# A scan layer in which four of 32 products du*B go over ScalarE and TensorE

### What is the reference?

```python
hs = silu(conv(hs) + conv_b)
dt_r, Bm, Cm = split(hs @ W_x.T)
dt = softplus(dt_r @ W_dt.T + b_dt)
def step(state, inp):
    dt_t, B_t, C_t, u_t = inp
    dA = exp(dt_t[:, :, None] * A)
    state = dA * state + dt_t[:, :, None] * B_t[:, None, :] * u_t[:, :, None]
    y = einsum('bin,bn->bi', state, C_t)
    return state, y
y = scan(step)(dt, Bm, Cm, hs) + hs * Dp
y = (y * silu(gate)) @ W_out.T
```

### Which lines change?

Four steps (MOVED: 7, 12, 20, 30) get their products du*B in a third way. TensorE transposes du and B so that tokens are on partitions, and ScalarE copies them to SBUF. There B is one number per partition, and ScalarE scales du by it, in four activations for each moved step. TensorE transposes the scaled blocks back into the PSUM banks that the scan reads. The pooled steps become 8, at other places, and VectorE multiplies in 20. The silu of the gate goes from step 5 to step 0, the pieces and their banks are put in another order, the spread of B takes its weights from one column that is broadcast, and two of four blocks of yg lie in sp_e.

```diff
-    PIECES = {g: at for g, at in ([(HS0 + i, (i, 1)) for i in range(4)] + [(CONV0 + i, (4 + 2 * i, 2)) for i in range(4)]
+    PIECES = {g: at for g, at in ([(DU[0][0], (0, 1)), (HS[0], (0, 1)), (DU[0][1], (1, 1))] + [(HS[i], (i, 1)) for i in (1, 2, 3)]
+                                  + [(CONV[i], (4 + 2 * i, 2)) for i in range(3)] + [(DU[1][0], (10, 1)), (CONV[3], (10, 2)), (DU[1][1], (11, 1))]
...
-                                  + [(GATE0 + i, (25 + i, 1)) for i in range(TB)])}
+                                  + [(GATE0 + i, (25 + i, 1)) for i in range(TB)] + [(BT, (29, 1))])}
...
-    POOLED = (2, 5, 9, 12, 16, 18, 21, 23, 25, 28)
-    OWNED = STEPS - len(POOLED)
+    POOLED = (3, 6, 9, 15, 18, 21, 23, 25)
+    MOVED = (7, 12, 20, 30)
+    SCALE_AT = {7: 4, 12: 9, 20: 17, 30: 28}
+    OWNED = STEPS - len(POOLED) - len(MOVED)
...
-    SILU_AT, SILU_GATE_AT, LN_AT, READ_AT = 12, 5, 24, 3
+    SILU_AT, SILU_GATE_AT, LN_AT, READ_AT = 12, 0, 24, 3
...
+            def du_by_tokens(c, p, q, i):
+
+                pe.wait_ge(s_du, c * IB + (2 + 2 * q))
+                for tb in (2 * i, 2 * i + 1):
+                    for j in range(2):
+                        at = (tb % 2) * 2 * P + j * P
+                        mm = nc.tensor.transpose(p_w[:, BANK[DU[q][i]], at:at + P], du[:, p, 2 * q + j, tb * P:(tb + 1) * P], ident_sb[:, :])
+                mm.then_inc(s_wk, 1)
+
+            def b_by_tokens(c):
+
+                R = BCR + RK
+                pe.wait_ge(s_wkf, count(c, XP) + 1)
+                for tb in range(TB):
+                    mm = nc.tensor.transpose(p_w[:, BANK[BT], tb * R:(tb + 1) * R], rest[:, tb * P:(tb + 1) * P], ident_sb[0:R, 0:R])
+                mm.then_inc(s_wk, 1)
...
+            def bu_from_tokens(c, p, k, j):
+
+                if k not in MOVED:
+                    return
+                pe.wait_ge(s_a, c * len(MOVED) + (MOVED.index(k) + 3))
+                wait_slot(pe, c, k, j)
+                for tb in range(TB):
+                    mm = nc.tensor.transpose(p_q[:, slot(p, k, j), tb * P:(tb + 1) * P], du_b[:, tb, j * P:(j + 1) * P], ident_sb[:, :])
+                mm.then_inc(s_bb, 1)
...
-                nc.tensor.matmul(p_q[:, slot(p, k, "spread"), :], pick_sb[:, n, :], parts[:, p, :], start=True, stop=True).then_inc(s_bb, 1)
+                nc.tensor.matmul(p_q[:, slot(p, k, "spread"), :], pick_sb[:, n:n + 1].broadcast_to([P, P]), parts[:, p, :], start=True, stop=True).then_inc(s_bb, 1)
...
                     if k + SPREAD_AHEAD < STEPS:
                         spread(c, p, k + SPREAD_AHEAD)
+                        bu_from_tokens(c, p, k + SPREAD_AHEAD, 0)
                     elif not last:
                         spread(c + 1, 1 - p, k + SPREAD_AHEAD - STEPS)
                     if k >= Y_LAG:
                         add_y(c, p, k - Y_LAG)
                     elif not first:
                         add_y(c + -1, 1 - p, STEPS + k - Y_LAG)
+                    if k + SPREAD_AHEAD < STEPS:
+                        bu_from_tokens(c, p, k + SPREAD_AHEAD, 1)
...
+            def empty_du(c, q, i):
+
+                act.wait_ge(s_a, c * len(MOVED) + (2 + q * sum(k < NS for k in MOVED)))
+                act.wait_ge(s_wk, count(c, DU[q][i]) + 1)
+                nc.scalar.copy(du_t[:, 2 * i:2 * i + 2, :], p_w[:, BANK[DU[q][i]], :].rearrange("p (t n) -> p t n", t=2)).then_inc(s_wkf, 1)
+
+            def scale_du(c, p, k):
+
+                i, n = MOVED.index(k), k % NS
+                act.wait_ge(s_wkf, count(c, DU[k // NS][1]) + 1)
+                if i == 0:
+                    at_least(act, s_bb, filled(c + -1, MOVED[-1]) + 2)
+                else:
+                    act.wait_ge(s_bb, filled(c, MOVED[i - 1]) + 2)
+                for tb in range(TB):
+                    op = nc.scalar.activation(du_b[:, tb, :], du_t[:, tb, :], ACT.Copy, scale=b_t[:, p, tb, n:n + 1])
+                op.then_inc(s_a, 1)
...
-                if k in POOLED:
+                if k in POOLED or k in MOVED:
                     return
                 q = k // NS
-                dve.wait_ge(s_bb, owned(c, k) + 1)
+                dve.wait_ge(s_bb, filled(c, k) + 1)
...
-                    dve.wait_ge(s_bu, c * (2 * OWNED) + (i * 2 + j + 1))
-                    dve.wait_ge(s_da, c * (2 * OWNED) + (i * 2 + j + 1))
+                    if k in MOVED:
+                        dve.wait_ge(s_bb, filled(c, k) + (j + 1))
+                    else:
+                        dve.wait_ge(s_bu, c * (2 * OWNED) + (owned(0, k) * 2 + j + 1))
+                    dve.wait_ge(s_da, c * (2 * in_sbuf(STEPS)) + (i * 2 + j + 1))
```

More of the change, by code:

```diff
@@ L769, in mamba @@
     TB = T // P
-    HS0, CONV0, YT2, XP, OUT0, OUT1, DT0, YT0, GATE0, G = 0, 4, 8, 10, 11, 12, 13, 17, 19, 23
-    BANK = [0, 1, 0, 1, 0, 1, 0, 1, 0, 1, 0, 1, 1, 1, 0, 1, 0, 1, 0, 1, 0, 1, 0]
-    OLD, OWN = (YT2, YT2 + 1, OUT0, OUT1), (YT0, YT0 + 1)
+    HS, CONV, DU = (1, 3, 4, 5), (6, 7, 8, 10), ((0, 2), (9, 11))
+    YT2, XP, OUT0, OUT1, DT0, YT0, GATE0, BT, G = 12, 14, 15, 16, 17, 21, 23, 27, 28
+    BANK = [1, 0, 1, 0, 1, 0, 1, 0, 1, 0, 1, 0, 1, 0, 1, 0, 0, 0, 1, 0, 1, 0, 1, 0, 1, 0, 1, 0]
+    OLD, OWN = (YT2, YT2 + 1, OUT0, OUT1), DU[0] + DU[1] + (YT0, YT0 + 1)
     FIRST = G - len(OLD) - len(OWN)
-    PIECES = {g: at for g, at in ([(HS0 + i, (i, 1)) for i in range(4)] + [(CONV0 + i, (4 + 2 * i, 2)) for i in range(4)]
+    PIECES = {g: at for g, at in ([(DU[0][0], (0, 1)), (HS[0], (0, 1)), (DU[0][1], (1, 1))] + [(HS[i], (i, 1)) for i in (1, 2, 3)]
+                                  + [(CONV[i], (4 + 2 * i, 2)) for i in range(3)] + [(DU[1][0], (10, 1)), (CONV[3], (10, 2)), (DU[1][1], (11, 1))]
                                   + [(YT2, (12, 1)), (YT2 + 1, (13, 1)), (XP, (14, 2)), (OUT0, (16, 2)), (OUT1, (18, 1))]
                                   + [(DT0 + i, (19 + i, 1)) for i in range(4)] + [(YT0, (22, 1)), (YT0 + 1, (23, 1))]
-                                  + [(GATE0 + i, (25 + i, 1)) for i in range(TB)])}
+                                  + [(GATE0 + i, (25 + i, 1)) for i in range(TB)] + [(BT, (29, 1))])}
     PROLOGUE = [g for g in PIECES if g not in OLD and g not in OWN]
     CRING, BRING = 4, 2
-    POOLED = (2, 5, 9, 12, 16, 18, 21, 23, 25, 28)
-    OWNED = STEPS - len(POOLED)
+    POOLED = (3, 6, 9, 15, 18, 21, 23, 25)
+    MOVED = (7, 12, 20, 30)
+    SCALE_AT = {7: 4, 12: 9, 20: 17, 30: 28}
+    OWNED = STEPS - len(POOLED) - len(MOVED)
+    FILLED = OWNED + 2 * len(MOVED)
     SLOTS = 4
-    USES = [(k, role) for k in range(STEPS) for role in ((0, 1) if k in POOLED else ("spread", 0, 1))]
+    USES = [(k, role) for k in range(STEPS) for role in ((0, 1) if k in POOLED or k in MOVED else ("spread", 0, 1))]
     BU_AHEAD = 3
@@ L790, in owned, with filled, in_sbuf @@
     def owned(c, k):
-        return c * OWNED + (k - sum(i < k for i in POOLED))
+        return c * OWNED + (k - sum(i < k for i in POOLED) - sum(i < k for i in MOVED))
+    def filled(c, k):
+        return c * FILLED + (k - sum(i < k for i in POOLED) + sum(i < k for i in MOVED))
+    def in_sbuf(k):
+        return k - sum(i < k for i in POOLED)
     def slot(p, k, role):
@@ L839, in mamba @@
         keep_now = m.sb("keep_now", [P, 2])
-        pick_sb = m.sb("pick", [P, NS, P], BF16)
+        pick_sb = m.sb("pick", [P, NS], BF16)
         xn_sb = m.sb("xn", [P, 2, KC, T])
@@ L852, in mamba @@
         carry = m.sb("carry", [P, 2, STEPS, 2])
-        yg, out_sb = m.sb("yg", [P, IB, T]), m.sb("out", [P, 2, 2, C])
+        du_t, du_b, b_t = m.sb("du_t", [P, TB, 2 * P]), m.sb("du_b", [P, TB, 2 * P]), m.sb("b_t", [P, 2, TB, NS])
+        yg, out_sb = m.sb("yg", [P, 2, T]), m.sb("out", [P, 2, 2, C])
         p_q = m.ps("q", [P, SLOTS, T])
         p_y, p_w = m.ps("y", [P, 2, T]), m.ps("w", [P, 2, T])
-        s_w, s_a, s_taps = m.sem("weights"), m.sem("a"), m.sem("taps")
+        s_w, s_a, s_taps = m.sem("weights"), m.sem("a_or_scaled"), m.sem("taps")
         s_xn, s_st = ([m.sem(f"{k}{i}") for i in range(2)] for k in ("xn", "stored"))
@@ L863, in mamba @@
         s_dt, s_du = m.sem("dt"), m.sem("du")
-        s_bb, s_da, s_bc = m.sem("b_spread"), m.sem("da"), m.sem("bc_in_dram")
+        s_bb, s_da, s_bc = m.sem("b_spread_or_moved"), m.sem("da"), m.sem("bc_in_dram")
         s_c = [m.sem(f"c_loaded{i}") for i in range(CRING)]
@@ L909, in _ @@
             sp.dma_start(w_dt[0:BCR + RK, :], w_dtT).then_inc(s_w, 16)
-            sp.dma_start(du[:, 0, :, :].rearrange("p a n -> p (a n)"), pick[:, :, :].rearrange("p a n -> p (a n)")
-                         ).then_inc(s_w, 16)
+            sp.dma_start(du[:, 0, 0, 0:NS], pick[:, :]).then_inc(s_w, 16)
             for i in range(2):
@@ L1001, in gated @@
                 mm.then_inc(s_wk, 1)
+            def du_by_tokens(c, p, q, i):
[11 more added lines that the diff above has]
+                mm.then_inc(s_wk, 1)
             def products(c, pn, half, g):
                 w = p_w[:, BANK[g], :]
```

(60 more changed lines are left out.)

### Where does the old version spend its time?

One profiled execution on the slowest core, in us unless ns is written; L12 is line 12 of the kernel. 1 busy time (PEld: TensorE's weight loads), 2 busy tenths in 40 slices (PEclk: granted clock), 3 DMA queues, 4 the chain that ended last, 5 costly groups with the idle time before them and its releaser, 6 DMA issues. The chain is left out here.

```text
span 9234.2 us, 145703 instructions
## 1 busy us (share of the span) xinstructions
PE 7899.7 (86%) x39122; PEld 5361.1 (58%) x39122; DVE 7443.9 (81%) x8586; ACT 5603.4 (61%) x9566; POOL 6859.5 (74%) x3316
## 2 busy tenths in 40 slices
PE   9999999987888888888888888888888888888789
PEld 2775577654555555555555555555555555555578
DVE  7004400218999999999999999999999999999986
ACT  1222122337777777777777777777777777777763
POOL 0000000008999999999999999999999999999972
PEclk9999999998999999999999999999999999999989
DMA  0000000443444444444444444444444444444352
GB/s 26 14 14 28 5 14 20 120 127 113 123 128 125 127 127 125 127 126 125 128 127 128 125 125 128 128 127 125 126 127 128 127 125 125 127 129 125 121 173 81
DMA packets 610624, 985.61 MB, mean 107 GB/s; under 512 B 60275, under 2 KB 245591, under 8 KB 600519
## 3 DMA queue, kind: packets, MB, share of 16 engines
q1 hardware_dynamic: 600647, 909.34, 30.9%
q0 software_dynamic: 9216, 67.11, 4.0%
HBM read 812.65 MB, written 96.47 MB: 98 GB/s over the span
## 5 line engine op out<-in xcount | busy, mean ns | idle before, releaser
L1377 POOL TENSOR_TENSOR mm_hc<-mm_h,mm_c 128x1024 f32<-128x1024 f32 x2048 | 4810.5, 2387 | 89.1 <-DVE mm_h L1325 79.4
L1325 DVE TENSOR_TENSOR_SCAN mm_h<-mm_da,mm_carry,mm_p_q 128x512 f32<-128x512 f32 x2816 | 3443.1, 1264 | 0.0
L1073 PEld LDWEIGHTS mm_p_y<-mm_ident,mm_hc 128*128 128x128 f32 x16384 | 2044.3, 148 | 463.7 <-issue 320.7
L1073 PE MATMUL mm_p_y<-mm_ident,mm_hc 128*128 128x128 f32 x16384 | 2272.2, 285 | 4.8 <-POOL mm_hc L1377 4.7
L1205 ACT ACTIVATE mm_da<-mm_dt,mm_a 128x512 f32<-128x512 f32 x2816 | 1871.0, 716 | 196.9 <-DMA mm_dt<-mm_sp_e 178.9
L1306 DVE TENSOR_TENSOR mm_p_q<-mm_du,mm_p_q 128x512 f32<-128x512 f32 x2816 | 1787.7, 681 | 107.9 <-POOL mm_du L1361 66.2
L1318 DVE TENSOR_TENSOR_SCAN mm_h<-mm_p_q,mm_carry,mm_bu 128x512 f32<-128x512 f32 x1280 | 1561.8, 1262 | 33.8 <-POOL mm_bu L1368 30.0
L1368 POOL TENSOR_TENSOR mm_bu<-mm_du,mm_b 128x1024 f32<-128x1024 f32 x640 | 1517.5, 2371 | 33.5 <-DMA mm_b<-bc 32.0
L1054 PE MATMUL mm_p_q<-mm_parts,mm_pick 128*128 128x512 bf16 x1408 | 572.1, 406 | 822.0 <-DVE mm_h L1325 611.5
L1193 ACT ACTIVATE mm_p_q<-mm_dt,mm_a 128x512 f32<-128x512 f32 x1280 | 864.1, 686 | 389.8 <-DVE mm_h L1325 233.6
L1043 PE MATMUL mm_p_w<-mm_hs,mm_taps 128*128 128x512 f32 x2048 | 962.8, 592 | 0.0
(11 more groups left out here) (236 smaller groups left out, 9279.7 us busy)
## 6 DMA issues: line engine op xcount, KB each, us to landing
mm_c<-bc SPq DMA_DIRECT2D x2048, 256.0 KB, 3.3
mm_b<-bc SPq DMA_DIRECT2D x640, 256.0 KB, 3.5
mm_dt<-mm_sp_e POOLq DMA_DIRECT2D x64, 1024.0 KB, 7.7
xn<-fc_xn SPq DMA_DIRECT2D x256, 128.0 KB, 2.1
mm_xn<-xn SPq DMA_DIRECT2D x64, 512.0 KB, 4.9
mix<-mm_out SPq DMA_DIRECT2D x128, 256.0 KB, 3.7
co_xo<-mix SPq DMA_DIRECT2D x128, 256.0 KB, 2.8
at_xT<-in_xT SPq DMA_DIRECT2D x4, 2048.0 KB, 10.4
```

The source lines that it names most:

```text
L1073: mm = nc.tensor.matmul(y_block(tb, j), hc[:, k % HB, j, tb * P:(tb + 1) * P], ident_sb[:, :], is_transpose=True, start=False, stop=(k % N ...
L1325: nc.vector.tensor_tensor_scan(h[:, k % 4, j, :], da[:, k % 4, j, :], p_q[:, slot(p, k, j), :], carry[:, p, k, j:j + 1], ALU.mult, ALU.add ...
L1377: nc.gpsimd.tensor_tensor(hc[:, k % HB, :, :], h[:, k % 4, :, :], c_sb[:, k % CRING:k % CRING + 1, :].broadcast_to([P, 2, T]), ALU.mult).t ...
```

### How fast was the old version?

| | |
|---|---|
| time, median of 3 runs | 9238.51 us (9233.41 to 9244.55) |
| time of the profiled execution | 9236.31 us |
| span of its trace | 9234.2 us |
| busy, TensorE / weight loads | 7899.7 us (86%) / 5361.1 us (58%) |
| busy, VectorE | 7443.9 us (81%) |
| busy, ScalarE | 5603.4 us (61%) |
| busy, GpSimd | 6859.5 us (74%) |
| VectorE in the scan layer: scans, L1325 and L1318 | 3443.1 and 1561.8 us |
| VectorE in the scan layer: products du*B, L1306 | 1787.7 us |
| GpSimd: products with C, L1377, and du*B, L1368 | 4810.5 and 1517.5 us |

### Did it help?

Run time stayed within half a per cent, up by 0.3%.

The changed kernel takes 9267.74 us (median of 7 runs, 9264.24 to 9272.51) against 9238.51 us: a ratio of 1.003, with a 95% interval of 1.002 to 1.004. It is slower by 0.3%, where 1.3% faster was forecast.

What follows compares the result with a forecast made beforehand. VectorE was taken to bound the scan layer; 150 us saved on its multiplications less 32 us of extra waiting gave 118 us gained from 9238.51 us, so 9120 us was predicted, range 9070 to 9210.

Steps and rivals of the forecast that it cites:

- The bound and the saving: Scan layer: VectorE is the bound and loses two multiplication pairs of 1.17 us per chunk, 150 us over 64 chunks.
- The sum: Scan layer, 64 chunks: 150 us saved on VectorE less 32 us of added waiting gives 118 us gained.
- The costs of what was added: Per chunk: ScalarE's scalings (0.43 us each) and copies about 9.5 us, to 86 of 103; TensorE 6 us, to 94.
- The wait of VectorE: Scan layer: TensorE's in-order queue keeps half its slack, so VectorE waits 0.5 us more per chunk, 32 us in all.
- The way to the other side: Moved steps: TensorE stands behind ScalarE's scalings and two work banks, VectorE waits 3 us more per chunk; 9280 us; slower 0.13.

### Why was the prediction wrong?

**The main cause.** The change lost its gain, and a little more, in one stretch of each chunk, because one of the four moved steps was step 20 and its scalings stood at step 17. With step 27 moved instead, its scalings at step 15, and as much work on every engine, the kernel took 9114.04 us, 1.3% less than before the change (ratio 0.9867, 0.9851 to 0.9884); with step 20 it took 9267.74 us, 0.3% more. In steps 18 to 22 TensorE and ScalarE work in turn, and at steps 20 to 24 VectorE waits for them 2.19 us per chunk, 138 us more than before over 64 chunks, which takes up the whole saving. Of the 154 us between the two kernels, 63 went when only the scalings were issued at step 15 (9204.42 us); the other 90 went with the place.

**The bound and the saving: right.** The prediction said that VectorE sets the pace of the scan layer and loses two pairs of multiplications per chunk, 2 x 1.17 us, 150 us in all. VectorE's busy time fell by 130.5 us. With step 27 moved in place of 20, it fell by 154.7 us (7443.9 to 7289.2), VectorE's waits in the layer rose by 33 us, and the time fell by 123 us (9237.43 to 9114.04, taken beside it). The sum had 150, 32 and 118 us: it holds for that choice of steps.

**The costs of what was added: right, or a little high.** A scaling was put at 0.43 us; four take 1.69 us, 0.42 each (each lasts 499 ns, and neighbours overlap). ScalarE was to be busy for 86 us of a chunk and TensorE for 94; in a chunk of 105.5 us the profile shows 84 (351.30 of 442 us) and 90 (378.71 of 442), 7 and 3 us more than before where 9 and 6 were forecast. Neither is full.

**The wait of VectorE: wrong, and this is the step that failed.** The prediction granted 0.5 us more waiting per chunk, since TensorE keeps half of its slack. Measured were 2.4 us (73 us of waits in the layer before the change, 225 us after, over 64 chunks). The slack was read as an average over the chunk, and it isn't spread evenly. Two things came together:

- Work was put ahead of an emptying that TensorE needs. ScalarE's four scalings for step 20, 1.69 us, stand ahead of the copy that empties the output projection's work bank, and TensorE stands 1.57 us for it. With the scalings issued two steps earlier that wait was gone, VectorE's wait at step 20 fell from 1.10 to 0.04 us per chunk, and the time to 9204.42 us. Two more scalings at the same place cost 112 us, about 66 of them with a lower clock of TensorE; ahead of the scalings for step 12, where ScalarE had time to spare before the next emptying, they cost nothing (9260.38 us). The Trainium skill says in "PSUM — Partial Sum Buffer", section "Engine vs sequencer instructions", that ScalarE's queue is strictly first in, first out. The trace agrees: the bank was full at 4591.0 us, and the copy began at 4593.78 us, right behind the scalings (1.69 us), two decays and a carry that were issued before it.
- The place had too little slack for VectorE to gain. Before the change VectorE took 10.57 us there on the mean, from its read of the first half of y out of PSUM to step 22, and TensorE's operand for step 22 (the row of B spread over the partitions) was ready only 0.79 us before VectorE came. With step 20 moved VectorE has 1.17 us less to do, and TensorE more: from the second half of the output projection to that row it took 10.73 us before and takes 11.17 (medians over the chunks), as two moved products are longer than one spread row. That is 0.44 of the 0.79 us, and when VectorE does wait for the row, it starts 0.12 to 0.48 us after the row's end in the trace, so about nothing is left. Indeed, even with the bank emptied in time the stretch lasts 10.52 us on the mean: almost nothing of the 1.17 us is gained. The limit there is TensorE's chain: projection, moved products, opening of the second half of y, split of the next chunk's B, a piece of its dt projection, spread row.

Where the moved products stand in that chain isn't the cause. With both issued ahead of the 24 matmuls that open the second half of y, the wait at step 20 went, the wait at step 22 grew from 0.82 to 2.05 us per chunk, and the time was 9259.64 us.

**The way to the other side was, in part, the one that came.** The prediction named it: TensorE behind ScalarE's scalings and the two work banks. It priced it at 3 us of waiting per chunk; 2.4 us came. The bank accounts for 63 of the 154 us between the two kernels; the thin margin behind step 20, which the prediction didn't name, accounts for the rest. This way was given too small a chance (0.13), though the step list of the change showed where a scaling stands beside the emptying of a bank.

What stays open: how much of the remaining wait at step 22 (0.83 us with the scaling earlier) could be had back. In that chain TensorE works without a gap but for one wait of 1.03 us for ScalarE's part of the split, ahead of a dt piece (1.25 us at the same place before the change), and the spread row of step 22 stands behind that piece. Neither the row ahead of the piece nor a third work bank was tried.

The Trainium skill's advice in "Perfetto Trace Analysis", section "Optimization Strategy", is to find the gaps on the engine that limits and what blocks it, and it says that a gap that repeats can mean too little PSUM for the next tile. The first half worked here: the loss showed as gaps of VectorE that come back before the same instructions in each chunk, 2.19 us at steps 20, 22 and 24. The trace agrees with the second as far as TensorE's 1.57 us for one of two work banks goes; no run here has more banks.

### What carries over to other kernels?

Work moved from the limiting engine to others with room is gained only in stretches where those others are ahead. So before choosing which iterations to move, read for each one, and for those right behind it, when its operand was ready and when the limiting engine came for it, and take those with the largest margin. In the kernel before, step 20's own row was 2.08 us early, but those of steps 22 and 24 only 0.79 and 0.36 us; at steps 26 to 31 the margin was 2.57 us or more (medians over the chunks). Don't put new work of an engine ahead of a copy that frees a buffer for a third engine, unless the first one had time to spare there.

### What was not expected of the hardware?

A wait of TensorE can cost more than its length. Where it stood 1.57 us before the output projection, the granted clock stayed at 1.00 (2.4 GHz) in that stretch, and four matmuls took 1.03 us. Two spare scalings on ScalarE made it stand 2.37 us, in 62 chunks. In 39 of them the clock fell right behind the wait: in one such chunk the next two windows of 4 us have 0.76 and 0.81 of full speed, and the same four matmuls took up to 1.91 us, which is the pace of the lower level of 1.2 GHz. VectorE then waited 4.4 to 4.5 us for TensorE's operands. In the other 23 the clock stayed at 1.00 after the same wait, and VectorE waited 2.8 us. What decides between the two is not shown. On the mean, 0.84 us of work on ScalarE cost 1.75 us per chunk. "TensorE: Matmul & The Clock Gate" of the Trainium skill, section "HAM oscillation — how this bites in real kernels", describes a clock that falls while TensorE waits for its operands, in every round of a loop. The trace agrees in 39 of the 62 chunks, and not in the other 23.
